# Projections into the free half of the score banks: an attention kernel whose keys and queries are projected outside the ring of PSUM banks

## The chip, the cores and the metric

One Trainium2 chip, one of its cores. The metric is the device time of one execution in microseconds (us); a shorter time is better. The five engines have queues of their own and meet only at semaphores: TensorE (PE; the loads of its weights are shown as PEld), VectorE (DVE), ScalarE (ACT), GpSimd (POOL) and SyncE (SP), which issues the DMAs.

## What is computed

Two layers on x of 2 x 1024 tokens with 128 features, each an attention and a feed-forward part behind a layer norm. The change touches the two attentions alone:

```python
# layer 0: 32 query heads of 64, 16 key/value heads, each shared by two query heads
scores = einsum('bhqd,bhkd->bhqk', q, k) / sqrt(64) + slope[h] * (key - query)
scores = where(query >= key, scores, -inf)
x = x + reshape(einsum('bhqk,bhkd->bhqd', softmax(scores), v)) @ W_out
# layer 1: 16 heads of 64, no slopes, causal; + bo behind the output matrix
```

Layer 0 goes on with a gated feed-forward part (384 wide), layer 1 with a mixture of 8 experts of which each token takes two, up to a capacity.

## The kernel before, in words

The class `Attention` holds the loop of both layers. A **unit** is one batch and one pair of heads (`units = BATCH * pairs`: 32 in layer 0, 16 in layer 1). A unit has 8 **tiles** (`QT`) of 128 queries; tile t sees (t + 1) * 128 keys, up to 512 of them in one chunk, so tiles 4 to 7 have two chunks. All tiles of all units are numbered through, and every engine runs the same list of steps s, each with its own share of the work of several tiles:

- PE (`tensor`, L409 to L507): transposes of the probabilities of tile s - 3 (`LAG`), first chunk (`turn(e, 0)`); `scores(s)`, three float32r matmuls a head and chunk, into `core.S[h]`; the second chunk's transposes (`turn(e, 1)`); the out-projection of a group of four tiles if one is due (`out`, by `outed`, L292); a projection if one is due (`project`, by `projected`, L268); then the products of probabilities and values, whose result stands in the bank `core.O` (`values`, by `values_due`).
- DVE (`vector`, L561 to L630): at first the subtraction that gives a projection's low part (`project`, L568), the reciprocal of the row sums of tile s - 2 (`recip`), one half of the transposes' copy to SBUF (`move`, L593), bias, mask and maximum of tile s in one pass a head (`most`, L582), the second chunk's copy, and the addition of an out-projection to x (`add`, L611).
- ACT (`scalar`, L511 to L557): the other half of the copies (`move`, L534), exp with the row sum of head 1 of tile s - 1 and of head 0 of tile s (`exp`, L525), the copy that gives a projection's high part (`project`, L517), and the copy of `core.O` when a group is complete (L557).
- POOL (`gpsimd`, L390): the probabilities times the reciprocal (`norm`, L398), once a pair of heads also the scaling and rounding of the next weights (`pool_weights`). SP (`sync`, L361) loads weights.

A unit needs four projections of 512 columns: keys and queries of its first half (m = 0, 1) and of its second half (m = 2, 3). In `projected` they are due at tiles 2 and 3 of the unit before (first half) and at tiles 0 and 1 of the unit itself (second half), one a step. Each is split into a high and a low float32r part (`split_of`).

The 8 PSUM banks of a core: `core.scores` has four, two a head (`core.S[h]`, 1024 columns); `core.TP[0]`, `core.TP[1]` and `core.PJ` form the **ring**; `core.O` is one, and all are then given out (TP0, TP1, O, PJ and four of scores). Transposes (two places each, one emptied by ACT and one by DVE), out-projections and projections take places in the ring in the order in which PE comes to them (`count_ring`, L302), place r in bank r % 3. Whoever fills place r first waits until place r - 3 is emptied (`wait_emptied`, L331). A projection's place counts as emptied when DVE has subtracted (`dve_moved`).

Tiles 0 to 3 have at most 512 keys and so need one bank a head; they take the two banks of a head by turns (`col = (t % 2) * 512`), and so do scores of tiles 1, 2 and 3 and the first chunk of tile 4 wait only for the maxima of the tile before the last:

```python
freed = s - 2 if t in (1, 2, 3) or (t == 4 and c == 0) else s - 1   # L432
wait(pe, self.maxed, 2 * freed + h + 1)                             # L439
```

## Time and profile before

| what | value |
|---|---|
| median of 3 runs | 1648.38 us (1647.94 to 1650.31) |
| the profiled execution's own time | 1647.16 us |
| its span, first to last instruction | 1645.4 us |
| granted TensorE clock, mean of the span | 0.973 |
| busy: PE, DVE, ACT, POOL | 1483.0, 1136.3, 1095.3, 616.0 us |

The profile is one execution. An engine is busy in the table while any of its instructions runs; a matmul that starts late within a run of others is counted as busy, so the distances between starts tell more than the busy time. In a timeline a row has the start (us from the span's beginning), the length, the engine, the line of the kernel, the operation, what it writes and reads, and how many instructions were merged; a bracket at the end tells how long the engine stood idle before it and what it then waited for. On ACT and DVE an instruction may start up to 0.1 us before the modelled end of the one ahead of it.

### The profile page before, as it was taken

What the parts mean: (1) busy time and instruction counts of PE and PEld (TensorE: products, weight loads), DVE (VectorE), ACT (ScalarE), POOL (GpSimd) and SP (SyncE); (2) the same over time, 40 slices, a digit from 0 to 9 for tenths busy, and PEclk for the clock granted to TensorE, in tenths of its full rate; (3) what the DMA queues carried; (4) which work ended last, traced back from release to release, by engine and by line L of the source; (5) the groups of instructions that cost most, each with busy time, mean ns of one, the idle gap of its engine ahead of it and who ended that gap; (6) DMA issues with size and microseconds to landing.
All of it is one profiled execution on the core that took longest, in us unless ns stands there. A gap on an engine that the chain in (4) does not pass through costs nothing. (4 is left out here: it accounts for less than half of the span.)

```text
span 1645.4 us, 38995 instructions
## 1 busy us (share of the span) xinstructions
PE 1483.0 (90%) x14462; PEld 957.6 (58%) x14462; DVE 1136.3 (69%) x3007; ACT 1095.3 (67%) x2610; POOL 616.0 (37%) x868
## 2 busy tenths in 40 slices
PE   5899999999999999999999997868999999999982
PEld 4556656566566565565665654555566665665652
DVE  5677777777777777777777775456777777777753
ACT  4667767777677677776776775246676776776752
POOL 2344444344444443444444432013434444434330
PEclk9999999999999999999999998988999999999995
DMA  1000000000000000000000000000000000000000
GB/s 48 5 2 6 7 2 6 7 1 7 6 2 6 7 2 6 6 7 2 6 6 2 3 2 16 12 11 5 1 6 7 2 6 6 2 7 3 1 2 27
DMA packets 19440, 10.99 MB, mean 7 GB/s; under 512 B 7849, under 2 KB 18994, under 8 KB 19250
## 3 DMA queue, kind: packets, MB, share of 16 engines
q1 hardware_dynamic: 19250, 8.47, 1.9%
q8 instruction: 118, 1.93, 0.5%
q14 instruction: 72, 0.59, 0.1%
HBM read 7.41 MB, written 1.05 MB: 5 GB/s over the span
## 5 line engine op out<-in xcount | busy, mean ns | idle before, releaser
L398 POOL TENSOR_SCALAR a_prob<-a_prob,a_recip 128x128 f32<-128x128 f32 (+7 forms) x768 | 566.3, 751 | 902.1 <-DVE a_recip L602 901.5
L525 ACT ACTIVATE a_prob<-a_prob,a_neg_max 128x128 f32<-128x128 f32 (+7 forms) x768 | 592.3, 771 | 203.8 <-DVE a_neg_max L582 203.8
L582 DVE CUSTOM_DVE_ANT_0 a_prob<-scores,a_rel 128x128 f32<-128x128 f32 (+7 forms) x768 | 549.3, 752 | 136.1 <-PE scores L442 136.1
L473 PE MATMUL O<-a_PT,a_V 128*64 128x512 f32 (+3 forms) x2304 | 435.5, 500 | 1.7 <-ACT a_PT L534 1.7
L458 PEld LDWEIGHTS TP<-ident,a_prob 64*128 64x128 f32 x4956 | 284.2, 138 | 207.7 <-issue 169.7
L458 PE MATMUL TP<-ident,a_prob 64*128 64x64 f32 x4956 | 365.2, 231 | 32.5 <-DVE a_Kl L568 19.5
L534 ACT ACTIVATE a_PT<-TP 128x512 f32<-128x512 f32 (+3 forms) x470 | 239.5, 510 | 102.2 <-PE TP L458 83.0
L442 PE MATMUL scores<-a_Kh,a_Qh 64*128 64x512 f32 (+3 forms) x1152 | 281.1, 393 | 28.0 <-DVE a_neg_max L582 24.9
L473 PEld LDWEIGHTS O<-a_PT,a_V 128*64 128x64 f32 x2304 | 141.6, 136 | 187.1 <-issue 157.3
L442 PE MATMUL scores<-a_Kl,a_Qh 64*128 64x512 f32 (+3 forms) x1152 | 241.3, 351 | 0.0
L442 PE MATMUL scores<-a_Kh,a_Ql 64*128 64x512 f32 (+3 forms) x1152 | 233.9, 345 | 0.0
L593 DVE COPY a_PT<-TP 128x512 f32<-128x512 f32 (+3 forms) x384 | 187.8, 489 | 55.2 <-PE TP L458 55.1
L458 PE MATMUL PJ<-ident,a_prob 64*128 64x64 f32 x1956 | 184.4, 229 | 1.7 <-POOL a_prob L398 1.1
L442 PEld LDWEIGHTS scores<-a_Kh,a_Qh 64*128 64x128 f32 x1152 | 146.1, 193 | 60.8 <-DVE a_neg_max L582 42.6
L458 PEld LDWEIGHTS PJ<-ident,a_prob 64*128 64x128 f32 x1956 | 148.9, 138 | 44.7 <-issue 39.2
L525 ACT ACTIVATION_READ_ACCUMULATOR a_prob<-a_prob,a_neg_max 128x1 f32 x768 | 146.7, 191 | 0.0
L593 DVE COPY a_PT<-PJ 128x512 f32<-128x512 f32 (+2 forms) x192 | 128.4, 669 | 23.9 <-PE PJ L458 20.0
L442 PEld LDWEIGHTS scores<-a_Kh,a_Ql 64*128 64x128 f32 x1152 | 137.5, 186 | 9.6
L442 PEld LDWEIGHTS scores<-a_Kl,a_Qh 64*128 64x128 f32 x1152 | 133.9, 187 | 7.6
L486 PE MATMUL PJ<-a_w_o,a_o_sb 128*128 128x128 f32 x736 | 105.1, 286 | 3.1
L486 PEld LDWEIGHTS PJ<-a_w_o,a_o_sb 128*128 128x128 f32 x736 | 89.1, 191 | 11.0 <-issue 7.9
L611 DVE TENSOR_TENSOR x<-PJ,x 128x512 f32<-128x512 f32 x92 | 63.6, 692 | 37.4 <-PE PJ L486 37.4
(147 smaller groups left out, 1288.8 us busy)
## 6 DMA issues: line engine op xcount, KB each, us to landing
x<-L_attn_inputs SPq DMA_DIRECT2D x4, 256.0 KB, 3.8
a_raw<-L_attn_W_qkv SPq DMA_DIRECT2D x16, 64.0 KB, 2.0
a_raw<-L_attn_W_qkv SPq DMA_DIRECT2D x32, 32.0 KB, 1.9
a_w_o<-L_attn_W_out SPq DMA_DIRECT2D x16, 64.0 KB, 1.9
out<-x SPq DMA_DIRECT2D x1, 1024.0 KB, 6.1
a_wv<-L_attn_W_qkv SPq DMA_DIRECT2D x1, 512.0 KB, 5.5
a_wv<-L_attn_Wv SPq DMA_DIRECT2D x1, 512.0 KB, 4.7
a_raw<-L_attn_Wq SPq DMA_DIRECT2D x8, 64.0 KB, 2.1
```

What stands on the lines that cost most here:

```text
L398: nc.gpsimd.tensor_scalar(p, p, self.recip[:, h, e % 4:e % 4 + 1], 0.0, ALU.mult, ALU.add)\
L442: mm = nc.tensor.matmul(core.S[h][:, col:col + k1 - k0], q[rows, :], k[rows, 0:k1 - k0], start=(i == 0), stop=(i == 2))
L458: mm = nc.tensor.transpose(self.bank(rs[half])[:, col:col + D], self.prob[h][e % 4][rows, k * P:(k + 1) * P], core.ident[rows, rows])
L473: mm = nc.tensor.matmul(core.O[h * D:(h + 1) * D, lo:512], self.V[:, b * QT + k, j * D:(j + 1) * D], self.PT[g][:, h, k, lo:512], start=(k ...
L486: mm = nc.tensor.matmul(self.bank(r)[:, k * C:(k + 1) * C], self.o_sb[q % 2][:, k * P:(k + 1) * P], self.w_o[p % 2][:], start=True, stop=True)
L525: nc.scalar.activation(p[:, 0:nk], p[:, 0:nk], ACT.Exp, bias=self.neg_max[:, h, e % 4:e % 4 + 1], scale=-1.0, accum_out=self.row_sum[:, h, ...
L534: nc.scalar.activation(self.PT[t // 4][:, :, 4 * c:4 * c + nk, q0:q0 + D], self.bank(r)[:, 0:2 * nk * D].rearrange("p (h k q) -> p h k q", ...
L582: nc.vector.tensor_tensor_reduce(out=self.prob[h][s % 4][:, 0:nk], in0=core.S[h][:, col:col + nk], in1=self.rel[:, SEQ - nk:SEQ], scale=-s ...
L593: nc.vector.tensor_copy(self.PT[t // 4][:, :, 4 * c:4 * c + nk, q0:q0 + D], self.bank(r)[:, 0:2 * nk * D].rearrange("p (h k q) -> p h k q" ...
L611: nc.vector.tensor_tensor(x, self.bank(r)[:].rearrange("p (n c) -> p n c", c=C), x, ALU.add)\
```

## The change

The projections leave the ring. Key projections (m even) go to the second bank of head 0, `core.S[0][:, 512:1024]`, query projections (m odd) to that of head 1. Tiles 0 to 3 have the first bank of each head for their scores, and each of them waits for the maxima of the tile just before it; the second chunk of tile 4 waits until the next unit's first two projections have been split. Key and query projections of one half are issued together: the second half's at tile 0 of the unit, the first half's at tile 2 of the unit before. ACT copies the first of the two at the end of that step and the second in the next step, behind exp of head 1; DVE subtracts the first at the next step's beginning and the second at its end. The out-projections are due at other steps: for the group of tiles 0 to 3 in tile 2 of the next unit (it was tile 0 of the one after), for that of tiles 4 to 7 in tile 0 of the second unit after (it was tile 1 of that). Two semaphores are new, `projects` and `split_lo`; a projection waits for the subtraction of the one that had its bank before, or for the maxima of tile 7.

```diff
@@ -239,7 +239,9 @@
         self.scored = sem("scored")
         self.maxed = sem("maxed")
         self.exped = sem("exped")
+        self.projects = sem("projected")
         self.split_hi = sem("split_hi")
+        self.split_lo = sem("split_lo")
         self.valued = sem("valued")
         self.o_copied = sem("o_copied")
         self.recip_done = sem("recip_done")
@@ -266,10 +268,15 @@
 
 
     def projected(self, s):
         u, t = (s + 6) // QT, s % QT
-        if t > 3 or not 0 <= u < self.units:
-            return None
-        return u, {2: 0, 3: 1, 0: 2, 1: 3}[t]
+        if t not in (0, 2) or not 0 <= u < self.units:
+            return ()
+        return ((u, 2), (u, 3)) if t == 0 else ((u, 0), (u, 1))
+    def split_count(self, u, m):
+        return 4 * u + m
 
     def split_of(self, u, m):
         if m == 0:
@@ -290,9 +297,9 @@
         return q, (2 * part, 2 * part + 1) if q % 2 else (part, part + 1)
 
     def outed(self, s):
-        for late in (10, 13):
+        for late in (7, 9):
             q = (s - LAG - late) // 4
-            if 0 <= q < self.n // 4 and s == 4 * q + LAG + late and late == (10 if q % 2 else 13):
+            if 0 <= q < self.n // 4 and s == 4 * q + LAG + late and late == (9 if q % 2 else 7):
                 return q
         return None
 
@@ -310,10 +317,6 @@
             done[engine] += parts
             self.emptied.append((engine, done[engine]))
 
-        self.split = {}
-        for m in range(2):
-            self.split[0, m] = len(self.split)
-            add(("project", 0, m), "dve")
         for s in self.steps():
             e = s - LAG
             for c in self.chunks(e):
@@ -321,9 +324,6 @@
                 add(("turn", e, c, 1), "dve")
             if (q := self.outed(s)) is not None:
                 add(("out", q), "dve")
-            if pj := self.projected(s):
-                self.split[pj] = len(self.split)
-                add(("project", *pj), "dve")
 
     def bank(self, r):
         return self.core.ring[r % 3]
@@ -377,7 +377,7 @@
                     .then_inc(self.scaled, 1)
             pool.wait_ge(self.scaled, 2 * p + 2)
         if p >= 2:
-            pool.wait_ge(self.filled, self.fill["project", 2 * (p - 2) + 1, 3] + 1)
+            pool.wait_ge(self.projects, self.split_count(2 * (p - 2) + 1, 3) + 1)
         nc.gpsimd.tensor_copy(self.w_hi[k][:], self.raw[k][:]).then_inc(self.hi_ready, 1)
         pool.wait_ge(self.hi_ready, p + 1)
         nc.gpsimd.tensor_tensor(self.w_lo[k][:], self.raw[k][:], self.w_hi[k][:].bitcast(F32), ALU.subtract)\
@@ -412,34 +412,37 @@
         def project(u, m):
             p, b, k = u // BATCH, u % BATCH, (u // BATCH) % 2
             part, half = 1 - m % 2, m // 2
-            r = self.fill["project", u, m]
             tok = slice(b * SEQ + half * 512, b * SEQ + (half + 1) * 512)
             if m == 0:
                 wait(pe, self.w_ready, p + 1)
-            self.wait_emptied(pe, r - 3)
-            out = self.bank(r)
-            nc.tensor.matmul(out[:], self.w_hi[k][:, part, :], self.xh[:, tok], start=True, stop=False)
-            nc.tensor.matmul(out[:], self.w_lo[k][:, part, :], self.xh[:, tok], start=False, stop=False)
-            nc.tensor.matmul(out[:], self.w_hi[k][:, part, :], self.xl[:, tok], start=False, stop=True)\
-                .then_inc(self.filled, 1)
+            if half == 0:
+                wait(pe, self.split_lo, self.split_count(u, m) - 2 + 1)
+            elif u > 0:
+                wait(pe, self.maxed, 2 * (QT * u - 1) + m % 2 + 1)
+            else:
+                wait(pe, self.split_lo, self.split_count(u, m) - 2 + 1)
+            out = core.S[m % 2][:, 512:1024]
+            nc.tensor.matmul(out, self.w_hi[k][:, part, :], self.xh[:, tok], start=True, stop=False)
+            nc.tensor.matmul(out, self.w_lo[k][:, part, :], self.xh[:, tok], start=False, stop=False)
+            nc.tensor.matmul(out, self.w_hi[k][:, part, :], self.xl[:, tok], start=False, stop=True)\
+                .then_inc(self.projects, 1)
 
         def scores(s):
             u, t = s // QT, s % QT
             if t % 4 == 0:
-                for m in ((0, 1) if t == 0 else (2, 3)):
-                    self.wait_emptied(pe, self.fill["project", u, m])
+                wait(pe, self.split_lo, self.split_count(u, 1 if t == 0 else 3) + 1)
             for c in self.chunks(s):
-                freed = s - 2 if t in (1, 2, 3) or (t == 4 and c == 0) else s - 1
+                if t == 4 and c == 1 and u + 1 < self.units:
+                    wait(pe, self.split_lo, self.split_count(u + 1, 1) + 1)
                 k0, k1 = c * 512, min((c + 1) * 512, (t + 1) * P)
                 kh, kl = self.split_of(u, 2 * c)
                 qh, ql = (q[:, t % 4 * P:(t % 4 + 1) * P] for q in self.split_of(u, 1 + 2 * (t // 4)))
                 for i, (q, k) in enumerate(((qh, kh), (qh, kl), (ql, kh))):
                     for h in range(2):
                         if i == 0:
-                            wait(pe, self.maxed, 2 * freed + h + 1)
+                            wait(pe, self.maxed, 2 * (s - 1) + h + 1)
                         rows = slice(h * D, (h + 1) * D)
-                        col = (t % 2) * 512 if t < 4 else k0
-                        mm = nc.tensor.matmul(core.S[h][:, col:col + k1 - k0], q[rows, :], k[rows, 0:k1 - k0],
+                        mm = nc.tensor.matmul(core.S[h][:, k0:k1], q[rows, :], k[rows, 0:k1 - k0],
                                               start=(i == 0), stop=(i == 2))
             mm.then_inc(self.scored, 1)
 
@@ -500,7 +503,7 @@
                 turn(e, 1)
             if (q := self.outed(s)) is not None:
                 out(q)
-            if pj := self.projected(s):
+            for pj in self.projected(s):
                 project(*pj)
             q, tiles = self.values_due(s)
             for k in tiles:
@@ -512,9 +515,9 @@
         nc, core, n = self.core.nc, self.core, self.n
 
         def project(u, m):
-            r = self.fill["project", u, m]
-            wait(act, self.filled, r + 1)
-            nc.scalar.activation(self.split_of(u, m)[0][:], self.bank(r)[:], ACT.Copy).then_inc(self.split_hi, 1)
+            wait(act, self.projects, self.split_count(u, m) + 1)
+            nc.scalar.activation(self.split_of(u, m)[0][:], core.S[m % 2][:, 512:1024], ACT.Copy)\
+                .then_inc(self.split_hi, 1)
 
         def exp(e, h):
             nk = (e % QT + 1) * P
@@ -543,11 +546,13 @@
                 move(s - LAG, 0)
             if 0 <= s - 1 < n:
                 exp(s - 1, 1)
+            for pj in self.projected(s - 1)[1:]:
+                project(*pj)
             if 1 in turns:
                 move(s - LAG, 1)
             if s < n:
                 exp(s, 0)
-            if pj := self.projected(s):
+            for pj in self.projected(s)[:1]:
                 project(*pj)
             q, tiles = self.values_due(s)
             if q is not None and tiles[-1] == 4 * (q % 2) + 3:
@@ -562,11 +567,10 @@
         nc, core, n = self.core.nc, self.core, self.n
 
         def project(u, m):
-            r = self.fill["project", u, m]
             hi, lo = self.split_of(u, m)
-            wait(dve, self.split_hi, self.split[u, m] + 1)
-            nc.vector.tensor_tensor(lo[:], self.bank(r)[:], hi[:].bitcast(F32), ALU.subtract)\
-                .then_inc(self.dve_moved, 1)
+            wait(dve, self.split_hi, self.split_count(u, m) + 1)
+            nc.vector.tensor_tensor(lo[:], core.S[m % 2][:, 512:1024], hi[:].bitcast(F32), ALU.subtract)\
+                .then_inc(self.split_lo, 1)
 
         def most(s, h):
             t, p = s % QT, s // (BATCH * QT)
@@ -578,9 +582,8 @@
             if s >= 4:
                 wait(dve, self.exped, 2 * (s - 4) + h + 1)
             slope = float(self.slopes[2 * p + h]) if self.alibi else 1.0
-            col = (t % 2) * 512 if t < 4 else 0
             nc.vector.tensor_tensor_reduce(
-                out=self.prob[h][s % 4][:, 0:nk], in0=core.S[h][:, col:col + nk], in1=self.rel[:, SEQ - nk:SEQ],
+                out=self.prob[h][s % 4][:, 0:nk], in0=core.S[h][:, 0:nk], in1=self.rel[:, SEQ - nk:SEQ],
                 scale=-slope / 8, scalar=3e38, op0=ALU.add, op1=ALU.min,
                 accum_out=self.neg_max[:, h, s % 4:s % 4 + 1]).then_inc(self.maxed, 1)
 
@@ -614,7 +617,7 @@
         for m in range(2):
             project(0, m)
         for s in self.steps():
-            if s >= 1 and (pj := self.projected(s - 1)):
+            for pj in self.projected(s - 1)[:1]:
                 project(*pj)
             if 0 <= s - 2 < n:
                 recip(s - 2)
@@ -628,6 +631,8 @@
                 move(s - LAG, 1)
             if (q := self.outed(s)) is not None:
                 add(q)
+            for pj in self.projected(s - 1)[1:]:
+                project(*pj)
 
 
 def attention_layer(core, name, nq, w_q, w_k, w_v, w_out, slopes, x_in=None, bo=None):
```

## Rows read from the trace of the kernel before

**Rows 1.** The page, busy us (share of the span) and instructions of each engine.

```profile
PE 1483.0 (90%) x14462; PEld 957.6 (58%) x14462; DVE 1136.3 (69%) x3007; ACT 1095.3 (67%) x2610; POOL 616.0 (37%) x868
```

**Rows 2.** Window over layer 0's loop: length, busy of each engine, clock, DMA, GB/s.

```profile
46.00:1003.00 957.00, 905.07 (x9260) 577.90 (x9262) 696.39 (x1852) 679.04 (x1597) 400.09 (x568) 1.00 0.02 5
```

**Rows 3.** Window over one unit, same columns (PE, PEld, DVE, ACT, POOL).

```profile
500.19:530.11 29.92, 28.43 (x295) 18.13 (x293) 21.86 (x59) 21.24 (x50) 11.79 (x16) 1.00 0.00 1
```

**Rows 4.** Waits of PE, whole span: us in total, times, longest.

```profile
PE TP L458 <- DVE a_Kl L568: 19.5, 46, 0.5
PE PJ L421 <- DVE a_Kl L568: 16.7, 44, 0.4
```

**Rows 5.** Timeline of PE, tile 7 of one unit to tile 4 of the next.

```profile
516.23 0.50 PE L442 MATMUL scores<-a_Kh,a_Qh 64*128 64x512 f32 x1 [0.48 <-DVE a_neg_max L582]
...
521.37 1.16 PE L486 MATMUL PJ<-a_w_o,a_o_sb 128*128 128x128 f32 x8
522.38 0.50 PE L421 MATMUL TP<-a_xh,a_w_hi 128*128 128x512 f32 x1
...
524.12 0.31 PE L442 MATMUL scores<-a_Kh,a_Ql 64*128 64x256 f32 x2
524.85 0.58 PE L458 MATMUL TP<-ident,a_prob 64*128 64x64 f32 x12 [0.42 <-DVE a_Kl L568]
525.51 1.13 PE L486 MATMUL PJ<-a_w_o,a_o_sb 128*128 128x128 f32 x8
526.40 0.47 PE L421 MATMUL TP<-a_xh,a_w_hi 128*128 128x512 f32 x1
...
527.27 0.87 PE L473 MATMUL O<-a_PT,a_V 128*64 128x256 f32 x8
528.07 0.27 PE L458 MATMUL TP<-ident,a_prob 64*128 64x64 f32 x1
...
528.59 0.42 PE L442 MATMUL scores<-a_Kh,a_Qh 64*128 64x384 f32 x2
...
529.21 0.97 PE L458 MATMUL TP<-ident,a_prob 64*128 64x64 f32 x16
530.11 0.50 PE L421 MATMUL PJ<-a_xh,a_w_hi 128*128 128x512 f32 x1
...
531.00 0.43 PE L458 MATMUL TP<-ident,a_prob 64*128 64x64 f32 x3
...
531.78 0.46 PE L442 MATMUL scores<-a_Kh,a_Ql 64*128 64x512 f32 x2
532.62 0.50 PE L421 MATMUL PJ<-a_xh,a_w_hi 128*128 128x512 f32 x1 [0.38 <-DVE a_Kl L568]
...
533.51 1.94 PE L473 MATMUL O<-a_PT,a_V 128*64 128x512 f32 x8
535.38 0.46 PE L458 MATMUL TP<-ident,a_prob 64*128 64x64 f32 x8
535.65 0.47 PE L442 MATMUL scores<-a_Kh,a_Qh 64*128 64x512 f32 x2
```

**Rows 6.** Timeline of ACT in tile 0 and tile 1.

```profile
523.38 0.60 ACT L517 ACTIVATE a_Kh<-TP 128x512 fp32r<-128x512 f32 x1 [0.67 <-PE TP L423]
524.02 0.60 ACT L534 ACTIVATE a_PT<-TP 128x512 f32<-128x512 f32 x1
524.52 0.39 ACT L525 ACTIVATE a_prob<-a_prob,a_neg_max 128x128 f32<-128x128 f32 x1
524.81 0.19 ACT L525 ACTIVATION_READ_ACCUMULATOR a_prob<-a_prob,a_neg_max 128x1 f32 x1
```

**Rows 7.** Timeline of DVE: the subtraction in tile 1, head 0's maximum of tile 3.

```profile
524.02 0.69 DVE L568 TENSOR_TENSOR a_Kl<-TP,a_Kh 128x512 fp32r<-128x512 f32 x1 [0.75 <-ACT a_Kh L517]
...
532.74 0.68 DVE L582 CUSTOM_DVE_ANT_0 a_prob<-scores,a_rel 128x512 f32<-128x512 f32 x1
```

**Rows 8.** Timeline of POOL: the normalisation of tile 7, both heads.

```profile
524.87 2.22 POOL L398 TENSOR_SCALAR a_prob<-a_prob,a_recip 128x1024 f32<-128x1024 f32 x2 [2.20 <-DVE a_recip L602]
```

## The prediction

> **What bounds the kernel now.** First the page's line of busy times: TensorE (PE) is busy 90% of the span, no other engine over 69% [rows 1]. That is a mean over unlike stages, so the next view is the windows: the attention loop of the first layer is 957 us of the span, at a granted clock of 1.00, the upper of the two levels [rows 2]; it has 32 units (a unit is one batch and one pair of heads), so 29.9 us each. One unit in a window of its own is 29.92 us long, with PE busy 28.43, DVE 21.86, ACT 21.24 and POOL 11.79 [rows 3]. So PE's order of work sets the pace, with 1.49 us a unit in which it does nothing, and perhaps more in which a slow start is counted as busy. The second layer's 16 units are built by the same code, so whatever a unit gains counts some 48 times.
>
> Third view, the waits: over the whole span PE waited 46 times for DVE's write of a_Kl before transposes, and 44 times before a projection [rows 4]. These are waits on the ring: a projection holds one of three banks until ACT has copied it and DVE has subtracted, and what comes three places later waits. The timeline shows both in one unit: 0.42 us ahead of tile 6's second transposes (524.85) and 0.38 us ahead of the query projection (532.62) [rows 5]. The true loss is larger than the marked one. Scores of tile 1 start their last pair at 524.12, with 0.12 us a pair the next work could start at 524.24, and it started at 524.85: 0.61 us. The 12 transposes would take 0.39 us (16 take 528.07 to 528.59, 0.52), yet the out-projection behind them starts 0.66 us later: 0.27. Scores of tile 3 end their issue at 532.01 (last pair at 531.78, 0.23 a pair) and the projection starts at 532.62: 0.61. Together 1.5 us a unit.
>
> **The change, part by part.** (a) The projections leave the ring: these 1.5 us have no cause any more. (b) TensorE work is the same: as many matmuls, transposes and columns, so nothing is added to or taken from the 26.8 us or so that PE needs without waits. (c) The order moves: tile 0 now holds the odd group's out-projection and both second-half projections; tile 1 loses an out and a projection (0.89 each, from 525.51 to 526.40 and on to 527.27 [rows 5]); tile 2 gains an out and a projection; tile 3 loses a projection. (d) Tiles 1 to 3, and the first chunk of tile 4, wait for the maxima of the tile before, no longer of the one before that. (e) ACT's second copy of each pair stands behind the next tile's exp of head 1, ahead of a move on which the ring depends; DVE's second subtraction stands at the end of its tile. (f) DMAs don't bound the loop. The loads of out weights are released by an out-projection that comes earlier, the other loads and POOL's rounding of weights wait for the same events under another name; I cost these at nothing, under cover of the tiles that lie between load and use, and would expect a DMA named ahead of PE if that were wrong.
>
> What (c) to (e) cost I work out by laying the new order on the clock of the unit in rows 5 to 8, each item by its start-to-start time. Up to tile 0's scores nothing differs.
>
> Tile 0: out at 521.37 as before (1.01), first projection at 522.38, the second at 523.27, since it has neither ring nor split to wait for (the maxima of tile 7 it needs are long done). Tile 6's transposes then start at 524.16, scores of tile 1 at 524.68, issued by 525.12. Their maxima of tile 0 were ready some 3 us before.
>
> Tile 1, ACT: the first copy is at 523.38 as before, done at 523.98 [rows 6], and ACT then idles until tile 6's transposes end, 0.74 us after their start (ACT took them at 524.02 where the projection ahead had begun at 522.38): 524.90. From there its queue has no gap: move 0.50 (524.02 to 524.52), exp of tile 0 0.38 (524.52 to 524.81, then 0.19 less 0.10 of overlap), second copy 0.50, move of tile 6's second chunk at most 0.50, exp of tile 1 about 0.48 (an estimate between that of 128 columns and the 0.50 to 0.60 of a 512-column pass), copy of O 0.50, move of tile 7 0.60 to its end [rows 6]. PE meets this queue twice. Tile 6's second chunk needs the bank that the first move empties at 525.50; with 0.1 us of handoff (0.14 from DVE's end at 524.71 to PE at 524.85 [rows 5, 7]) PE starts at 525.60 instead of 525.12, a new wait of 0.48. Then 0.39 of transposes and 0.80 of values (527.27 to 528.07) bring PE to tile 7's transposes at 526.79.
>
> Tile 1, POOL: tile 7's normalisation starts when DVE has the reciprocal, behind the first subtraction of 524.02 [rows 7], which doesn't move; so it still runs from 524.87 for 2.22 us, to 527.09 [rows 8]. Before, PE came to these transposes at 528.07 and found them ready; now it comes at 526.79, passes head 0 and waits for head 1, some 0.15 us. Scores of tile 2 start at 527.45 (DVE's maxima of tile 1 are done at 526.2: 1.2 us to spare), issued by 528.07.
>
> Tile 2: ACT's queue ends at 524.90 + 0.50 + 0.38 + 0.50 + 0.50 + 0.48 + 0.50 + 0.60 = 528.36 with the move of tile 7; PE's second transposes of tile 7 start near 528.40, a wait of 0.33 (before it was 0.38: 529.21 to 530.11 for 0.52 of work). Then 0.52 of transposes, 0.89 of out and two projections of 0.89: 531.59.
>
> Tile 3: transposes and scores 1.01 (531.00 to 532.01), values 1.87 (533.51 to 535.38), tile 4's first transposes 0.28: scores of tile 4 start at 534.75. Before they started at 535.65 [rows 5]. DVE's maxima of tile 2 are done some 2.5 us ahead of tile 3's scores. Its maxima of tile 3 take 0.61 each (532.74 to its accumulator's end, less overlap [rows 7]) after scores that end at 532.83: done 534.13, 0.6 us to spare. The second subtraction follows, 534.74, and the second chunk of tile 4, which now needs it, is due at 535.5: 0.8 to spare. From tile 4 to tile 7 all orders are as before.
>
> So 0.90 us a unit: 1.5 us of ring waits go, 0.6 come back as waits on ACT's moves and on POOL. 46 units have this pattern (each layer's first has no transposes of a unit before it, its last no projection behind it), as the 46 and 44 waits say [rows 4]: 41 us. The profiled execution took 1647.16 us, 1.76 more than its span of 1645.4, which I keep. 1647.16 - 41 = 1606; the median of the runs is 1648.38, and 1.2 us on top make 1607.
>
> A rule against this change: the Trainium skill, "PSUM — Partial Sum Buffer", section "PSUM bank collisions raise a hardware error", holds that two engines must never be in one bank and quadrant at once, and that it has to be guarded by bank. By that, giving four tiles one bank a head makes PE stand still while DVE reads, where it now writes the other bank; the trace agrees as far as it shows such a wait where one bank a head is already the rule (tile 7, 516.23 [rows 5]). By the rule alone each of four tiles pays; by the schedule none does.
>
> **Rivals.** (1) The loop's other queues take it all: PE comes to tile 7 earlier, but POOL and ACT don't deliver earlier. If tile 7's transposes still start near 528.07, tile 2's 1.78 us of moved work comes on top of them: 528.07 + 0.52 + 0.62 + 0.33 + 0.52 + 3 x 0.89 + 1.01 + 1.87 + 0.28 = 535.9, 0.2 later than now; with the start in between, no change: 1640 to 1655. For it: ACT has no gap in 3.4 us there. Against: the copy and subtraction that start POOL don't move. (2) Slower: single-bank scores. Tile 7 of the kernel before already waits for the tile before it: PE takes up head 1 at 516.23 after 0.48 of idle time [rows 5]. If tiles 1 to 4 paid 0.48 each, that is 1.92 less the 0.90 gained, 1.0 a unit, 1695. It decides where DVE's second maximum comes later than PE's next scores: the margins above are 3, 1.2, 2.5 and 0.6 us, so DVE would have to be over 0.6 late at tile 4 and over 1.2 at tile 2; behind each subtraction that waits for ACT it could be. (3) More is gained: if ACT's queue were faster than I have it, the 0.96 us of waits that I leave in tiles 1 and 2 shrink as well: 1.86 x 46 = 86, 1562. (4) The clock. In the unit's window it is 1.00 with 1.49 us idle [rows 3]; waits of 0.5 us have not lowered it. If it fell to 1.2 GHz through tiles 1 and 2, some 5.5 us of work would take twice as long, 250 us in all: 1860. The Trainium skill, "TensorE: Matmul & The Clock Gate", section "A second HAM failure mode: psum-queue depth-cycling", names short pauses between bank groups as a way into such swings; no row here shows one.
>
> **How the numbers follow.** The forecast with its own spread (0.6 to 1.2 us a unit: 1592 to 1621) 0.55; a part of it only (1621 to 1644) 0.13; rival 1 0.14, of it half within 0.2% (about 3.3 us, what a measurement of this kernel can tell from no change), the rest split to both sides; rival 2 0.13; rival 3 0.04; rival 4 0.01. Faster 0.55 + 0.13 + 0.04 + 0.03 = 0.75; same 0.08; slower 0.13 + 0.01 + 0.03 = 0.17. The range leaves out most of rivals 2 to 4: 1590 to 1650.
>
> **What would show it.** Right: no wait of PE for a_Kl or a_Ql ahead of transposes or projections; a unit of 29.0 us; new waits of about 0.5 us ahead of tile 6's second transposes for ACT's a_PT, 0.1 to 0.2 for POOL's a_prob ahead of tile 7's; tile 7's wait for a_neg_max unchanged. Rival 1: long POOL or a_PT waits and a unit of 29.9. Rival 2: waits of scores for a_neg_max four or five times a unit, not once. Wrong above all would be the gapless queue of ACT in tile 1, worked out from single rows, or a subtraction that blocks DVE ahead of maxima.

## The result

The changed kernel takes 1587.7 us (median of 4 runs), the kernel before 1648.2: a ratio of 0.963, 95% interval 0.962 to 0.965. Forecast were 1607 us and a range of 1590 to 1650, so the sign and most of the mechanism came true, and the gain was half as large again: 60 us instead of 41.

The page's line of busy times, which answers [rows 1]: every engine has the busy time it had to within 4 us, but for PE with 26 us less, and all of it stands in a shorter span.

```profile
PE 1456.6 (92%) x14462; PEld 956.5 (60%) x14462; DVE 1136.3 (72%) x3007; ACT 1091.9 (69%) x2610; POOL 617.1 (39%) x868
```

One unit in a window of its own, which answers [rows 3]:

```profile
501.07:529.79 28.72, 27.86 (x296) 18.13 (x292) 21.84 (x59) 21.16 (x50) 13.42 (x20) 1.00 0.01 2
```

28.72 us for 29.92: 1.20 a unit instead of the 0.90 forecast. In the profiled executions the spans differ by 59.6 us. By the starts of ACT's copies of O (two a unit; the first and the last of each layer are 79.27 and 1013.92, 1147.78 and 1601.77 before, 77.65 and 974.42, 1108.44 and 1545.68 after), 37.9 of it lie in the first layer's loop and 16.8 in the second's, 1.6 ahead of the first, 0.2 more is spent between the layers, and 3.5 come behind the last copy, where all but the last out-projections is the same code.

Not all of this is gained in the units. Of the 37.9, 1.7 belong to a stretch of 3.4 us in the last unit of the first layer in the profiled execution before: its granted clock is 0.50 (1.2 GHz) from 1006.6 to 1010.0, and that unit's two copies of O lie 10.36 us apart, in the second layer's last unit 8.67. And of the 3.5 behind the last copy, 3.2 stand between DVE's last write and the issue of the output's DMA (5.63 us before, 2.44 after):

```profile
1633.23 0.15 DVE L1003 TENSOR_REDUCE moe_any_kept<-gate_keep 1x1 int32<-1x8 f32 x1
1638.86 0.40 SPq L1121 DMA_DIRECT2D out<-x  x1
```

```profile
1577.02 0.15 DVE L1008 TENSOR_REDUCE moe_any_kept<-gate_keep 1x1 int32<-1x8 f32 x1
1579.46 0.40 SPq L1126 DMA_DIRECT2D out<-x  x1
```

It is 5.5 to 6.0 us in e1, e9 and e10 below as well, of which e9 and e10 hold the whole change, and 2.4 to 2.5 in all others; why is open.

The waits of PE over the whole span, which answer [rows 4]: DVE's a_Kl is gone from them. Beside the two rows shown stand smaller ones and those of other stages; the a_neg_max row was 24.9 us and 53 times before.

```profile
PE scores L445 <- DVE a_neg_max L585: 27.1, 58, 0.5
...
PE TP L461 <- ACT a_PT L537: 7.9, 34, 0.6
```

The timeline of PE from tile 0 to tile 4, which answers [rows 5] (add 18.11 us to stand on the prediction's clock):

```profile
503.26 1.16 PE L489 MATMUL TP<-a_w_o,a_o_sb 128*128 128x128 f32 x8
504.18 0.48 PE L425 MATMUL scores<-a_xh,a_w_hi 128*128 128x512 f32 x1
...
504.95 0.39 PE L425 MATMUL scores<-a_xh,a_w_hi 128*128 128x512 f32 x1
...
505.73 0.27 PE L461 MATMUL TP<-ident,a_prob 64*128 64x64 f32 x1
...
506.25 0.36 PE L445 MATMUL scores<-a_Kh,a_Qh 64*128 64x256 f32 x2
...
506.57 0.28 PE L445 MATMUL scores<-a_Kh,a_Ql 64*128 64x256 f32 x2
...
507.13 0.58 PE L461 MATMUL TP<-ident,a_prob 64*128 64x64 f32 x11 [0.22 <-ACT a_PT L537]
...
508.44 0.27 PE L461 MATMUL PJ<-ident,a_prob 64*128 64x64 f32 x1
...
509.19 0.42 PE L445 MATMUL scores<-a_Kh,a_Qh 64*128 64x384 f32 x2
...
510.07 0.27 PE L461 MATMUL TP<-ident,a_prob 64*128 64x64 f32 x1
...
510.71 1.16 PE L489 MATMUL TP<-a_w_o,a_o_sb 128*128 128x128 f32 x8
...
513.17 0.27 PE L461 MATMUL TP<-ident,a_prob 64*128 64x64 f32 x1
...
513.87 0.40 PE L445 MATMUL scores<-a_Kh,a_Ql 64*128 64x512 f32 x2
514.20 1.94 PE L476 MATMUL O<-a_PT,a_V 128*64 128x512 f32 x8
...
516.34 0.48 PE L445 MATMUL scores<-a_Kh,a_Qh 64*128 64x512 f32 x2
```

And the one wait of that stretch that only the row of the weight load shows, ahead of head 1 of tile 7's transposes (PEld):

```profile
508.92 0.14 PEld L461 LDWEIGHTS PJ<-ident,a_prob 64*128 64x128 f32 x1 [0.16 <-POOL a_prob L398]
```

Both new waits are where the prediction put them: PE stands ahead of tile 6's second transposes (their scores' last pair at 506.57, with 0.12 a pair ready at 506.69, started at 507.13: 0.44, forecast 0.48), and 0.16 us for POOL (forecast 0.15); the old one ahead of tile 7's second transposes (510.07) is 0.27 (forecast 0.33). What differs is the block of out-projection and pair: 503.26 to 505.73 is 2.47 us, forecast 1.01 + 0.89 + 0.89 = 2.79; and in tile 2, 510.71 to 513.17, 2.46 for 2.67. The second projection of a pair begins 0.77 us after the first (504.18, 504.95).

### The profile page after: what moved, and what is told of

Read it like the earlier page. It is cut to its first block and busy times, and to the rows that moved or that the text cites. A ratio compares the mean times of both kernels' runs of the same rounds, so it can differ in the third digit from the quotient of the medians.

```text
span 1585.8 us, 39035 instructions
## 1 busy us (share of the span) xinstructions
PE 1456.6 (92%) x14462; PEld 956.5 (60%) x14462; DVE 1136.3 (72%) x3007; ACT 1091.9 (69%) x2610; POOL 617.1 (39%) x868
## 5 line engine op out<-in xcount | busy, mean ns | idle before, releaser
L461 PEld LDWEIGHTS TP<-ident,a_prob 64*128 64x128 f32 x4616 | 278.7, 138 | 162.9 <-issue 121.5
L445 PE MATMUL scores<-a_Kh,a_Qh 64*128 64x512 f32 (+3 forms) x1152 | 277.2, 391 | 30.0 <-DVE a_neg_max L585 27.1
L596 DVE COPY a_PT<-TP 128x512 f32<-128x512 f32 (+3 forms) x384 | 211.4, 551 | 61.6 <-PE TP L461 61.6
L537 ACT ACTIVATE a_PT<-TP 128x512 f32<-128x512 f32 (+3 forms) x385 | 188.5, 490 | 96.0 <-PE TP L461 51.8
L461 PE MATMUL PJ<-ident,a_prob 64*128 64x64 f32 x2296 | 237.5, 231 | 8.6 <-ACT a_PT L537 3.9
L461 PEld LDWEIGHTS PJ<-ident,a_prob 64*128 64x128 f32 x2296 | 180.1, 138 | 82.8 <-issue 59.3
L445 PEld LDWEIGHTS scores<-a_Kh,a_Qh 64*128 64x128 f32 x1152 | 139.9, 190 | 61.5 <-DVE a_neg_max L585 44.8
L596 DVE COPY a_PT<-PJ 128x384 f32<-128x384 f32 (+2 forms) x192 | 106.0, 552 | 31.2 <-PE PJ L461 31.2
L537 ACT ACTIVATE a_PT<-PJ 128x512 f32<-128x512 f32 (+3 forms) x191 | 93.1, 488 | 46.9 <-PE TP L461 40.4
L572 DVE TENSOR_TENSOR a_Kl<-scores,a_Kh 128x512 fp32r<-128x512 f32 x96 | 66.4, 692 | 66.6 <-ACT a_Kh L519 66.6
L519 ACT ACTIVATE a_Kh<-scores 128x512 fp32r<-128x512 f32 x96 | 57.4, 598 | 58.5 <-PE scores L427 58.4
```

The source lines that it names most:

```text
L445: mm = nc.tensor.matmul(core.S[h][:, k0:k1], q[rows, :], k[rows, 0:k1 - k0], start=(i == 0), stop=(i == 2))
L461: mm = nc.tensor.transpose(self.bank(rs[half])[:, col:col + D], self.prob[h][e % 4][rows, k * P:(k + 1) * P], core.ident[rows, rows])
L519: nc.scalar.activation(self.split_of(u, m)[0][:], core.S[m % 2][:, 512:1024], ACT.Copy)\
L537: nc.scalar.activation(self.PT[t // 4][:, :, 4 * c:4 * c + nk, q0:q0 + D], self.bank(r)[:, 0:2 * nk * D].rearrange("p (h k q) -> p h k q", ...
L572: nc.vector.tensor_tensor(lo[:], core.S[m % 2][:, 512:1024], hi[:].bitcast(F32), ALU.subtract)\
L596: nc.vector.tensor_copy(self.PT[t // 4][:, :, 4 * c:4 * c + nk, q0:q0 + D], self.bank(r)[:, 0:2 * nk * D].rearrange("p (h k q) -> p h k q" ...
```

## The experiments

Each is set against runs of the kernel before on the same chip. The unit is the distance from one unit's copy of O of the even group to the next unit's; it is the steadier number, since totals also hold what happens at the layers' starts (last section). Shares of the change are read from the first six rows.

| kernel | median us | ratio to before (95%) | unit us |
|---|---|---|---|
| before | 1648.2 | 1 | 29.92 |
| e1: single bank alone | 1648.7 | 1.000 (0.999 to 1.001) | 29.93 |
| e4: outs moved alone | 1637.3 | 0.994 (0.993 to 0.996) | 29.70 |
| e13: out of the ring alone | 1615.7 | 0.981 (0.980 to 0.983) | 29.21 |
| e2: out of the ring, outs moved | 1601.1 | 0.970 (0.968 to 0.973) | 28.95 |
| after: and in pairs | 1587.7 | 0.963 (0.962 to 0.965) | 28.72 |
| e3: after, outs where they were | 1587.9 | 0.963 (0.960 to 0.967) | 28.71 |
| e6: after, out inside the pair | 1585.5 | 0.961 (0.959 to 0.964) | 28.69 |
| e10: after, 128-row transpose inside the pair | 1597.1 | 0.969 (0.968 to 0.971) | 28.84 |
| e9: after, 64-row transpose inside the pair | 1625.8 | 0.986 (0.983 to 0.988) | 29.33 |
| e8: after, values moved to tile 6 | 1583.1 | 0.961 (0.960 to 0.963) | 28.56 |
| e5: after, even out in tile 6 | 1558.9 | 0.946 (0.944 to 0.947) | 27.94 |
| e11: e5, copy of O later | 1557.4 | 0.946 (0.944 to 0.948) | 27.94 |
| e12: e11, reciprocal first | 1549.1 | 0.940 (0.938 to 0.941) | 27.74 |

### What one bank a head costs (e1)

```diff
-                freed = s - 2 if t in (1, 2, 3) or (t == 4 and c == 0) else s - 1
+                freed = s - 1
-                        col = (t % 2) * 512 if t < 4 else k0
+                        col = k0
-            col = (t % 2) * 512 if t < 4 else 0
+            col = 0
```

> The kernel before with one part of the change alone: tiles 0 to 3 have one bank a head and each tile waits for the maxima of the tile just before it; projections stay in the ring and the out-projections where they were. Theory of the schedule (DVE's maxima are done 0.7 us or more before PE's next scores in tiles 1 to 4): no change, 1645 to 1652 us, one marked wait of scores for a_neg_max a unit as before. Rival (single bank costs, and the change would have gained more without it): four more waits near 0.48 us a unit, up to 1736 us.

No change, and the wait for the maxima is the one that tile 7 had (24.9 us and 53 times before):

```profile
PE scores L442 <- DVE a_neg_max L582: 25.3, 54, 0.5
```

The second bank of tiles 0 to 3 bought nothing; rival 2 of the prediction has no ground here, and in the changed kernel, too, the row stands near one wait a unit (27.1 us, 58 times).

### Out of the ring, outs, pairs: one at a time (e13, e4, e2)

e13 is the changed kernel with this edit of `projected` and the out-projections' old steps (10 and 13); e2 has only the edit of `projected`; e4 is the kernel before with the new steps.

```diff
-        if t not in (0, 2) or not 0 <= u < self.units:
-            return ()
-        return ((u, 2), (u, 3)) if t == 0 else ((u, 0), (u, 1))
+        if t > 3 or not 0 <= u < self.units:
+            return ()
+        return ((u, {2: 0, 3: 1, 0: 2, 1: 3}[t]),)
```

> The changed kernel with projections one a step and out-projections where they were before: of the change only the place in PSUM and its waits are left, four blocks of whole-array matmuls a unit as before. Theory (the 1.5 us of ring waits go, about 0.4 us comes back as a wait for ACT's move in tile 1; blocks and order are worth the rest of the 1.20): a unit of 28.7 to 28.9 us by the waits, plus nothing for blocks, 1590 to 1602. Rival (order and pairing are what the gain needs): above 1610.

> The kernel before with the out-projections alone moved to where the change has them (tile 0 and tile 2), projections still in the ring. Theory (the ring is what bounds these tiles, an out-projection holds a place in it wherever it stands, and the blocks of whole-array matmuls stay four): within 0.3 us a unit of before, 1635 to 1655. Rival (the move of the outs carries part of the gain by itself): below 1630.

> The changed kernel, but its projections one a step as in the kernel before (tiles 2, 3, 0, 1), still outside the ring. Theory P (a pair of projections issued back to back costs TensorE 1.55 us where two alone cost 1.78, and this 0.23 twice a unit is what the prediction lacked): the pairs' saving goes, up to 0.46 x 48 = 22 us, 1600 to 1610. Rival S (the saving is eaten by waits on POOL and ACT in tile 1, since a query projection in tile 1 fills time in which PE now waits): 1585 to 1595.

e13 gains 0.71 us a unit, less than the 1.0 to 1.2 expected, and at 1615.7 us it lies where the rival had it (above 1610): out of the ring alone is 0.71 of the 1.20, and order and pairing are needed for the rest. One reason is in its timeline (PE, tile 1):

```profile
485.41 0.58 PE L461 MATMUL TP<-ident,a_prob 64*128 64x64 f32 x11 [0.22 <-ACT a_PT L537]
486.24 1.13 PE L489 MATMUL PJ<-a_w_o,a_o_sb 128*128 128x128 f32 x8 [0.25 <-DVE a_PT L596]
```

The out-projection waits 0.25 us for DVE's move of transposes, whose place in the ring it takes. The prediction had counted these 0.27 us [rows 5, 524.85 to 525.51] among what the projections cause; they belong to the out, which is still in the ring. Moving the outs as well brings 0.26 more (e2), moving them without the projections 0.22 (e4, as expected within 0.3). Pairs bring the last 0.23, from e2 to after. So theory P held for e2 in its range, 1601.1 in 1600 to 1610, at half of its full size of 0.46: what a pair saves is on the path in part. e2's tile 3 shows a projection alone (PE, its last scores, the projection, the values behind it):

```profile
490.18 0.39 PE L445 MATMUL scores<-a_Kh,a_Ql 64*128 64x512 f32 x2
490.51 0.50 PE L425 MATMUL scores<-a_xh,a_w_hi 128*128 128x512 f32 x1
490.85 0.40 PE L426 MATMUL scores<-a_xh,a_w_lo 128*128 128x512 f32 x1
491.09 0.40 PE L427 MATMUL scores<-a_xl,a_w_hi 128*128 128x512 f32 x1
491.41 1.94 PE L476 MATMUL O<-a_PT,a_V 128*64 128x512 f32 x8
```

Scores could have let it start at 490.41 (490.18 + 0.23): 0.10 late, with no wait named. Its first matmul takes 0.34 and its last 0.32, where the inner distance of a pair is 0.23: 0.2 more. But in the changed kernel, with no projection there, values too begin 0.33 us after the last scores (513.87 to 514.20), so the 0.10 at the entry is paid either way. From those scores to the values it is 1.23 us with the projection (490.18 to 491.41) and 0.33 without: 0.90 us for three inner distances, 0.69, so that 0.2 us of a lone projection are no work. The one in tile 1 gives the same, between transposes and values (483.79 to 484.83 for 0.15, 0.89), so for the two of a unit it is 0.4. Of it 0.2 comes back after the change as PE's wait for POOL, which e2 does not have: from tile 7's first transposes to the scores of tile 2 it is 0.75 us after the change (508.44 to 509.19) and 0.54 in e2 (485.64 to 486.18). That leaves about the 0.23 measured.

### Is it the pair, or what stands at its ends? (e6, e9, e10)

```diff
+            for pj in self.projected(s)[:1]:      # e6, in PE's steps
+                project(*pj)
             if (q := self.outed(s)) is not None:
                 out(q)
-            for pj in self.projected(s):
+            for pj in self.projected(s)[1:]:
                 project(*pj)
```

```diff
             out = core.S[m % 2][:, 512:1024]
+            if m % 2 and u + half > 0:             # e9
+                nc.tensor.transpose(out[:, 0:D], core.ident[0:D, :], core.ident[0:D, 0:D])
+            if m % 2 and u + half > 0:             # e10
+                nc.tensor.transpose(out[:, 0:P], core.ident[:], core.ident[:])
```

> The changed kernel with the out-projection of tiles 0 and 2 between the two projections of a pair instead of ahead of both; work and waits are otherwise the same. Theory P (what a pair saves is the turn from another kind of matmul into a projection and out of it again, about 0.1 us each): a projection alone takes 0.87 to 0.90 us again, two pairs cost 0.4 us more a unit, 1600 to 1608. Rival (the pair is short because both read the same tokens, or because no semaphore stands between, and the surplus came from ACT): 1585 to 1592.

> The changed kernel with one extra transpose of 64 rows (of the constant identity, into the bank that the second projection then overwrites) between the two projections of a pair; its own work is 64 columns. Theory B (TensorE loses some 0.2 us for every block of whole-array 128 x 128 matmuls between half-array work, at entry and exit; the change makes two blocks a unit out of four): each pair is split into two blocks, 0.2 to 0.3 us longer, 0.3 to 0.5 us a unit, 1600 to 1612. Rival (what counts is how many projections stand next to each other, or the surplus came from ACT): 1588 to 1592.

> The same place and the same constant, but a whole-array transpose of 128 rows between the two projections. Theory B: the block isn't broken; only the work of 128 columns is added, under 0.1 us a pair, so 1587 to 1595 and clearly less than with the transpose of 64 rows. Rival (any matmul of another kind between two projections costs, be it whole or half): as much as there, 1600 to 1612.

e6 refuted the theory as it was put for it: with the out-projection between them, two projections are no longer neighbours, and the unit is 28.69. PE in its tile 0:

```profile
473.94 0.51 PE L425 MATMUL scores<-a_xh,a_w_hi 128*128 128x512 f32 x1
...
474.75 1.05 PE L489 MATMUL TP<-a_w_o,a_o_sb 128*128 128x128 f32 x8
475.56 0.47 PE L425 MATMUL scores<-a_xh,a_w_hi 128*128 128x512 f32 x1
```

Projection 0.81 us, out 0.81 us (0.92 where it opens a block): all three are matmuls of the whole array, 128 rows by 128 columns, and inside such a block nothing is lost, whatever its order. Scores and transposes use 64 rows, values 64 columns. e9 puts one 64-row transpose between the two projections, e10 one of 128 rows:

```profile
518.79 0.48 PE L427 MATMUL scores<-a_xh,a_w_hi 128*128 128x512 f32 x1
...
519.34 0.40 PE L429 MATMUL scores<-a_xl,a_w_hi 128*128 128x512 f32 x1
519.67 0.27 PE L426 MATMUL scores<-ident 64*128 64x64 f32 x1
519.87 0.50 PE L427 MATMUL scores<-a_xh,a_w_hi 128*128 128x512 f32 x1
520.20 0.39 PE L428 MATMUL scores<-a_xh,a_w_lo 128*128 128x512 f32 x1
...
521.28 0.37 PE L447 MATMUL scores<-a_Kh,a_Qh 64*128 64x256 f32 x2
```

```profile
506.07 0.48 PE L427 MATMUL scores<-a_xh,a_w_hi 128*128 128x512 f32 x1
...
506.62 0.40 PE L429 MATMUL scores<-a_xl,a_w_hi 128*128 128x512 f32 x1
506.86 0.27 PE L426 MATMUL scores<-ident 128*128 128x128 f32 x1
506.89 0.47 PE L427 MATMUL scores<-a_xh,a_w_hi 128*128 128x512 f32 x1
507.20 0.39 PE L428 MATMUL scores<-a_xh,a_w_lo 128*128 128x512 f32 x1
...
508.27 0.37 PE L447 MATMUL scores<-a_Kh,a_Qh 64*128 64x256 f32 x2
```

From the first projection's start to the scores of tile 1 it is 2.07 us after the change (504.18 to 506.25), 2.20 in e10 (506.07 to 508.27) and 2.49 in e9 (518.79 to 521.28). The larger transpose costs 0.13, the smaller 0.42: the matmul ahead takes 0.33 for 0.24, it has 0.20 to itself for 0.03, and the first behind takes 0.33 for 0.31. So 0.3 us go with leaving the whole array and coming back. The loads of the transposes' weights (PEld) show one part of it, in e9 and in e10:

```profile
519.66 0.13 PEld L426 LDWEIGHTS scores<-ident 64*128 64x128 f32 x1 [0.36 <-issue]
```

```profile
506.62 0.14 PEld L426 LDWEIGHTS scores<-ident 128*128 128x128 f32 x1
```

In e10 the load begins with the matmul ahead (506.62) and 0.24 us before its own; in e9 it begins 0.32 us after the matmul ahead (519.34), at the time of its own (519.67).

Over the unit that makes 0.12 in e10 and 0.61 in e9: twice 0.13 and twice 0.42, less, for the most part, the wait for POOL in tile 1, which a later start takes up. Both totals lie above what was expected. e9 costs 0.61 a unit where 0.3 to 0.5 had been expected, and its total is another 9 us more than 0.61 x 48; e10's 1597.1 is 2 us over its 1587 to 1595, with 0.13 a pair instead of under 0.1 and the 3.5 us longer end shown above. The last section has more on such differences. The Trainium skill says it as a rule: "TensorEngine Tiling (Array Packing)", section "Key Properties", has TensorE drain when the tiling mode changes. The traces agree as far as they show time lost at each such change, and give the price here: 0.3 us for a break in a whole-array block (e9 against e10), and 0.2 for a lone projection at a border that is already a change, from scores or transposes to values (e2).

### What was left (e3, e5, e8, e11, e12)

In `outed` the same two numbers stand in the condition two lines below, too, and change with them; e11 is e5 with the edit of ACT, and e12 is e11 with the edit of DVE.

```diff
-        for late in (7, 9):                        # outed
+        for late in (10, 13):                      # e3
+        for late in (11, 9):                       # e5, e11, e12: even groups in tile 6
```

```diff
-        return q, (2 * part, 2 * part + 1) if q % 2 else (part, part + 1)     # values_due
+        return q, ((0, 1), (2, 3), (4,), (5, 6, 7))[part] if q % 2 else (part, part + 1)   # e8
```

```diff
-            q, tiles = self.values_due(s)          # e11, e12: ACT, copy of O
-            if q is not None and tiles[-1] == 4 * (q % 2) + 3:
+            for late in (1, 0):
+                q, tiles = self.values_due(s - late)
+                if q is None or tiles[-1] != 4 * (q % 2) + 3 or late != 1 - q % 2:
+                    continue
```

```diff
+            if 0 <= s - 2 < n:                     # e12: DVE
+                recip(s - 2)
             for pj in self.projected(s - 1)[:1]:
                 project(*pj)
-            if 0 <= s - 2 < n:
-                recip(s - 2)
```

> The changed kernel, but the out-projections in tiles 0 and 1 as in the kernel before, none in tile 2. Theory S (in tile 1 PE waits for ACT's move of tile 6 and for POOL's tile 7, some 0.6 us that an out-projection of 0.92 us would fill): faster than the changed kernel by 0.3 to 0.5 us a unit, 1565 to 1575. Rival (the order of the outs makes no difference, all of the gain is the ring's): 1585 to 1590.

> The changed kernel with the out-projection of the even groups in tile 6 instead of tile 2. Theory W (the 0.8 us in which PE waits in tile 7 for DVE's maxima of tile 6 can be filled with work that waits for nothing; the out then forms a third block of whole-array matmuls, which costs 0.2): 0.5 to 0.7 us a unit less, 1555 to 1565. Rival (the out also moves DVE's addition into tile 6, the maxima of tile 7 come later and the wait only moves): 1580 to 1592.

> The changed kernel with one of the two value products of tile 5 in tile 6 (2, 2, 1, 3 instead of 2, 2, 2, 2). Theory W: tile 7's wait for the maxima of tile 6 is filled by work that was there anyway, without a further block of whole-array matmuls: 0.6 to 0.8 us a unit less, 1550 to 1560. Rival (tile 6's scores then wait for tile 5's maxima, one bank a head, and the wait only moves one tile forward): 1580 to 1590.

> The kernel with the out-projection in tile 6, and with ACT's copy of O for an even group one step later, behind the first copy of the projections of tile 2. Theory Q (in tile 1 ACT's queue has no gap, so PE waits some 0.3 us in tile 2 for ACT's move of tile 7, which stands behind this copy; the prediction had this wait): 0.2 to 0.35 us a unit less than the 27.94 of that kernel, 1540 to 1550. Rival (the move of tile 7 waits for PE's own transposes, which wait for POOL): no change, 1555 to 1562.

> The same kernel, and DVE takes the reciprocal of a step ahead of a projection's subtraction instead of behind it, so that POOL starts tile 7's normalisation some 1 us earlier. Theory Q (PE waits for POOL's second head ahead of tile 7's transposes, 0.15 us by the prediction): 0.1 to 0.2 us a unit less than the kernel without it, 1535 to 1543. Rival (ACT's queue in tile 1 hides it): the same within 3 us.

e3 did not gain: by the starts in its trace the out, a third block there, makes tile 1 1.10 us longer; tile 2 is 0.89 shorter without it, the wait for POOL shrinks, and from tile 7's first transposes to its second it is 0.22 less; nothing is left. e5 gained 0.78 us a unit, more than expected, with a third block too: tile 7's wait for the maxima (the a_neg_max row) is down from 27.1 us and 58 times to 4.1 and 11, and did not come back elsewhere. e8 has the same wait filled, with values taken from tile 5, and gained 0.16, as its rival had it: the row is down to 5.0 us and 12 times, but the wait moved one tile forward. From the first scores of tile 7 to the transposes behind them it is 0.65 us less than after the change (495.96 to 497.54 for 497.15 to 499.38), from those of tile 6 to the values behind them 0.48 more (492.12 to 494.00 for 494.43 to 495.83): head 1 of tile 6 now waits for the maxima of tile 5, which end at 492.54.

e11 changed nothing, which is the rival's expectation: ACT's queue was not what held tile 7. POOL was. The normalisation of tile 7 in e11 and in e12 (POOL; it starts behind the reciprocal), and the last transposes of head 0 and the first of head 1 in PE's timeline:

```profile
495.68 2.21 POOL L398 TENSOR_SCALAR a_prob<-a_prob,a_recip 128x1024 f32<-128x1024 f32 x2 [2.09 <-DVE a_recip L607]
```

```profile
490.91 2.22 POOL L398 TENSOR_SCALAR a_prob<-a_prob,a_recip 128x1024 f32<-128x1024 f32 x2 [0.76 <-DVE a_recip L607]
```

```profile
497.73 0.22 PE L461 MATMUL TP<-ident,a_prob 64*128 64x64 f32 x1
...
497.95 0.27 PE L461 MATMUL TP<-ident,a_prob 64*128 64x64 f32 x1
```

```profile
494.30 0.22 PE L461 MATMUL TP<-ident,a_prob 64*128 64x64 f32 x1
...
494.36 0.22 PE L461 MATMUL TP<-ident,a_prob 64*128 64x64 f32 x1
```

In e11 head 1 starts 0.22 us after head 0's last pair; in e12, where POOL is done a microsecond before PE comes, 0.06. That is the 0.16 of the prediction, and the unit shrank by 0.20, as expected; the total misses its 1535 to 1543, since e11 had stayed at 1557.4. ACT's move of tile 7 in e11, with no copy of O ahead of it, shows that ACT is the one that waits:

```profile
498.44 0.60 ACT L537 ACTIVATE a_PT<-PJ 128x512 f32<-128x512 f32 x1 [0.59 <-PE TP L461]
```

e12, at 1549.1 us, is 2.4% below the changed kernel by the medians (1549.1 / 1587.7), each timed against the same kernel before.

## Why the prediction was right, and where it was wrong

- **What bounds, and the ring's waits: right in kind.** PE's waits for a_Kl are gone, and nothing took their place one to one. But of the 1.5 us counted, 0.27 belonged to the out-projection's place in the ring (e13), 0.1 of the 0.61 in tile 3 is the change from scores to another kind of matmul, which is paid with and without a projection (e2), and of the 0.61 in tile 1 0.44 comes back as the wait for ACT. Out of the ring alone is worth 0.71.
- **(b), "TensorE work is the same": the step that failed.** Matmuls and columns are the same in number, but the schedule gave every projection the 0.89 us of a projection that stands with an end against half-array work, in a pair too (and 0.89 where its own rows, 526.40 to 527.27, have 0.87). A pair costs 1.55 (504.18 to 505.73), not 1.78, twice a unit, and the out ahead of it 0.92, not 1.01. Four blocks of whole-array matmuls a unit became two. The two blocks are 0.53 shorter than forecast (2.47 for 2.79, 2.46 for 2.67). About 0.23 of it is lost on the way, most of it where the schedule let transposes pass into values or an out without loss: 507.13 to 508.44 is 1.31 for 1.19, 510.07 to 510.71 0.64 for 0.52. So scores of tile 4 stand at 516.34 + 18.11 = 534.45, forecast 534.75: the missing 0.30 a unit, 14 us over 46 units. e2 shows 0.23 from pairing alone, and e9, which breaks the pairs, loses 0.61.
- **(c) to (e), the new waits: right in place and size** (0.44 for 0.48, 0.16 for 0.15, 0.27 for 0.33). The cause given for tile 2's wait was wrong: not ACT's gapless queue (e11 took the copy of O out of it, and ACT then idled 0.59 us ahead of the move, to no effect on PE) but the three places of the ring: the move of tile 7 can only begin when PE's transposes end.
- **(d), single banks: right.** e1 is no slower, so rival 2 falls. Of rival 1 the 0.16 us for POOL was real (e12) and no more. Rival 3, a larger gain, lay on the right side, but its cause, a faster queue of ACT, was not it: the wait in tile 1 was there. Rival 4 was not seen in the loop: the granted clock of the unit is 1.00.
- **The sum.** The two loops gained 37.9 + 16.8 us; less the 1.7 of the lower clock before, that is 53 of the profiled 59.6, or 44 units of 1.20 (46 were counted). 53 us alone, taken from 1648, would be 1595, inside the range. The rest was put at nothing: 1.7 at the lower clock, 1.6 ahead of the first copy and 3.5 behind the last, of which 3.2 stand ahead of the output's DMA. So the pairs made the gain larger than forecast, and what lies outside the units carried it past the range's lower end, by 2 us; no step of the prediction speaks of that second part, and what decides it stays open.

## What to carry to other kernels

Price a moved matmul by its neighbours: where kernels alternate between whole-array and half-array matmuls, each change of kind costs TensorE time (0.2 to 0.3 us a block here) that no wait row of PE shows, and putting matmuls of one kind side by side is a gain of its own. A resource that double-buffers something (here the second score bank) is worth giving away where the consumer is done well before the producer returns; the distances in the timeline say so beforehand. And independent work belongs in the step whose wait is longest (e5 gained more than the pairs did), not where it happens to become ready, and it should be taken from a step that can spare it (e8 could not).

## What the runs showed of the hardware that had not been expected

Beside the 0.2 to 0.3 us that a block of whole-array matmuls costs between half-array ones, the beginning of a layer's loop does not always run at the same clock. Windows of e9 and of the changed kernel at the first layer's start (length, busy of each engine, granted clock, DMA share, GB/s), e9 first:

```profile
50.00:60.00 10.00, 9.47 (x36) 5.83 (x38) 4.71 (x18) 5.39 (x17) 1.67 (x4) 0.58 0.00 0
60.00:70.00 10.00, 8.66 (x67) 6.55 (x63) 6.40 (x19) 5.31 (x14) 2.52 (x4) 0.57 0.01 2
```

```profile
50.00:60.00 10.00, 8.43 (x64) 5.59 (x62) 7.42 (x26) 7.57 (x23) 2.83 (x6) 1.00 0.00 0
60.00:70.00 10.00, 7.99 (x80) 5.80 (x82) 7.14 (x19) 7.47 (x16) 4.78 (x6) 1.00 0.01 2
```

In e9 the granted clock is at the lower level, 1.2 GHz, for most of these 20 us (means of 0.58 and 0.57) while PE is busy 9.47 and 8.66 of each 10, and its first copy of O is at 83.70, against 77.65 after the change; between the layers e9 needs 143.1 us (last copy 998.48, first 1141.60), the changed kernel 134.0. In this execution of e9 (its span is 1630.1 us) that makes 6 and 9 us which belong to no full unit. e9's four runs spread from 1620.2 to 1631.8 us, at mean granted clocks of 0.973 to 0.962, so this one is the longest of them. What decides whether a layer starts at the lower clock stays open; it is why units, and not totals, are compared above.
